# A fused text-token, attention and expert kernel: segment routing and chunk closing in another order, and the experts' second bias as a one-row matrix product

### Which function is being tuned?

```python
h = tok(x)                                   # layernorms, three convolutions, a projection to 64
h = concatenate([h, txt], axis=1)            # 128 + 77 = 205 tokens of 64 per batch
h = h + attn(layernorm(h))                   # gated linear attention, a scan in time
h = h + ffn(layernorm(h))

def ffn(x):
    gate_logits = x @ gate_w + gate_b
    topk_vals, topk_idx = top_k(gate_logits, 2)
    topk_w = softmax(topk_vals)
    h = relu(einsum('bsh,ehf->bsef', x, w1) + b1)          # 16 experts, 64 -> 128
    expert_out = einsum('bsef,efh->bseh', h, w2) + b2      # 128 -> 64; b2 is the second bias
    moe = sum(topk_w[..., None] * take(expert_out, topk_idx), axis=2)
    return layernorm(x + moe) * gamma + beta
```

### Which lines change?

Four things. The second bias no longer goes over VectorE: TensorE starts each result with a product of one row of ones and one row of the bias, 256 columns wide, and the second products accumulate on it; ScalarE's eviction is then the final result. The last segment is routed in turn 18 instead of at the start of turn 19, and scattered at that turn's end. In the regular turns `count` goes ahead of the third convolution instead of behind it, and `assign` directly behind `take_offsets`. `close_last` and the store of a chunk go to the start of the next turn (`FINISH`), while the turns before 20 keep only `close_first` in the middle; the load of the residual stream moves behind the store.

```diff
 plan():
-                if c < len(chunks) and c in gathered_at and gathered_at[c] < (t, pos):
+                if c < len(chunks) and c in gathered_at and gathered_at[c] < (t, pos) and (pos or t > NG + 3):
                     closes[t, pos] = c
+                    finishes[(t, pos) if t > NG + 3 else (t + 1, 0)] = c
-                    while room > 1 and seg_scatter < len(segs) and (segs[seg_scatter].routed, 1 if t < NG + 3 else 0) <= (t, gap):
+                    while room > 1 and seg_scatter < len(segs) and (segs[seg_scatter].routed - (segs[seg_scatter].routed == NG + 3),
+                                                                    3 if segs[seg_scatter].routed == NG + 3 else 1) <= (t, gap):
+        def routed_at(t, last):
+            return [s for s in SEGS if (s.routed == t + 1 == NG + 3 if last else s.routed == t < NG + 3)]
 sync:
-                if (t, 1) in CLOSE and (t, 0) not in CLOSE:
-                    load_stream(CLOSE[t, 1])          # was between places 2 and 3
+                if (t, 0) in FINISH:                  # between places 4 and 5
+                    store_chunk(FINISH[t, 0])
+                expert_rows(t, 5)
                 if on(t + 1):
                     load_x(t + 1)
+                if (t, 1) in CLOSE:
+                    load_stream(CLOSE[t, 1])
 vector:
-            def bias_results(t, k):
-                for q in RESULTS_AT.get(places(t, k), ()):
-                    dve.wait_ge(expert_result_copied, q + 1)
-                    o = o_tiles[q % ORING]
-                    dve.tensor_tensor(o[:, :, :], o[:, :, :], experts[WHICH[q]][:, :, 192:256], ALU.add).then_inc(expert_result_ready, 1)
-                for s in routed_at(t, True):          # was first in the turn (t = 19)
-                    choose(s)
-                    take_offsets(s)
-                    assign(s)
...
+                if (t, 0) in FINISH:
+                    close_last(FINISH[t, 0])
                 for s in routed_at(t, False):
                     take_offsets(s)
+                    assign(s)
...
+                for s in routed_at(t, True):          # now in turn 18, take_offsets and assign a little later
+                    choose(s)
 scalar, evict():
-                        act.activation(o_tiles[...], tile[:, 0, 256:512], ACT.Copy).then_inc(expert_result_copied, 1)
+                        act.activation(o_tiles[...], tile[:, 0, 256:512], ACT.Copy).then_inc(expert_result_ready, 1)
 tensor, expert_steps():
                     if result is not None:
+                        pe.matmul(tile[:, 0, 256:512].rearrange("p (n f) -> p n f", n=4), all_ones[0:1, :],
+                                  experts[WHICH[result]][0:1, :, 192:256], start=True, stop=False)
                         pe.wait_ge(hidden_ready, result + 1)
                         for n in range(4):
                             mm = pe.matmul(tile[:, 0, 256 + 64 * n:320 + 64 * n], hid[result % 2][:, n, :],
-                                           experts[WHICH[result]][:, n, 128:192], start=True, stop=True)
+                                           experts[WHICH[result]][:, n, 128:192], start=False, stop=(n == 3))
 tensor, the turn:
-                for s in routed_at(t, True):          # was first in the turn (t = 19)
-                    count(s)
                 expert_steps(t, 4)
+                for s in routed_at(t, False):
+                    count(s)
                 if on(t):
                     conv(1, t, 2)
-                for s in routed_at(t, False):
-                    count(s)
...
                 expert_steps(t, 10)
+                for s in routed_at(t, True):          # now in turn 18
+                    count(s)
```

More of the change, by code:

```diff
@@ L57, in plan @@
     steps, at_place, step_place, out_place, open_from = [], {}, {}, {}, {}
-    moves, closes, gathered_at, closed_at = {}, {}, {}, {}
+    moves, closes, finishes, gathered_at, closed_at = {}, {}, {}, {}, {}
     scatter_left = {s.no: s.width for s in segs}
@@ L165, in plan @@
     places = (at_place, moved, act_weights, results)
-    return segs, chunks, seg_of_slot, steps, places, moves, closes, (which, before, shared), buffer, open_from, t
+    return segs, chunks, seg_of_slot, steps, places, moves, (closes, finishes), (which, before, shared), buffer, open_from, t
 WRING, MORE = 4, 8
@@ L277, in build @@
         QR = 4 * 128
-        SEGS, CHUNKS, SEG_OF, STEPS, AT, MOVES, CLOSE, (WHICH, BEFORE, SHARED), BUFFER, OPEN_FROM, TURNS = plan(SIZES, NG)
+        SEGS, CHUNKS, SEG_OF, STEPS, AT, MOVES, (CLOSE, FINISH), (WHICH, BEFORE, SHARED), BUFFER, OPEN_FROM, TURNS = plan(SIZES, NG)
         STEPS_AT, MOVED_AT, ACT_WEIGHTS_AT, RESULTS_AT = AT
@@ L373, in build @@
         expert_product_done = sem("expert_product_done")
-        expert_result_copied = sem("expert_result_copied")
         expert_result_ready = sem("expert_result_ready")
@@ L436, in gains @@
             return table[k][:, :].rearrange("p (w j) -> p w j", w=w).unsqueeze(2).to_broadcast([128, w, GB, J])
-        SEQ = (("ct_late",), ("c10", 0, relu_done[1], 3, 1), ("m0",), ("turned", 2, turned_result_copied, 1, 1),
+        SEQ = (("c10", 0, relu_done[1], 3, 1), ("m0",), ("turned", 2, turned_result_copied, 1, 1),
                ("hacc0", 3, attention_out_ready, 2, 1), ("m1",), ("hacc1", 3, attention_out_ready, 2, 2), ("m2",),
                ("tok", 2, tokens_ready, 2, 2), ("c11", 0, relu_done[1], 3, 2), ("m3",), ("ms", 3, act_step_done, 0, 0),
-               ("cx1", 2, act_step_done, 0, 0), ("m4",), ("c12", 0, relu_done[1], 3, 3), ("ct",), ("var1", 2, act_step_done, 0, 0),
+               ("cx1", 2, act_step_done, 0, 0), ("m4",), ("ct",), ("c12", 0, relu_done[1], 3, 3), ("var1", 2, act_step_done, 0, 0),
                ("cx3", 3, act_step_done, 0, 0), ("m5",), ("c30", 1, relu_done[3], 2, 1), ("var3", 3, act_step_done, 0, 0), ("m6",),
@@ L448, in build @@
                ("v", 2, values_ready, 1, 1), ("q", 2, queries_ready, 1, 1), ("o", 2, act_step_done, 0, 0), ("c20", 0, relu_done[2], 2, 1), ("m9",),
-               ("sc0", 2, masked_scores_ready, 4, 1), ("sc1", 2, masked_scores_ready, 4, 2), ("m10",),
+               ("sc0", 2, masked_scores_ready, 4, 1), ("sc1", 2, masked_scores_ready, 4, 2), ("m10",), ("ct_last",),
                ("sc2", 2, masked_scores_ready, 4, 3), ("sc3", 2, masked_scores_ready, 4, 4),
@@ L470, in build @@
                         if o_ is not None:
-                            place("step", k, expert_result_copied, o_ + 1)
+                            place("step", k, expert_result_ready, o_ + 1)
                         elif h_ is not None:
@@ L475, in build @@
                             place("step", k, turned_tile_copied, x_ + 1)
[L476 to L479, removed]
+                elif name in ("ct", "ct_last"):
+                    for s in routed_at(t, name == "ct_last"):
+                        place("ct", s.no, offsets_read, s.no + 1)
                 else:
@@ L494, in on @@
             return 0 <= g < NG
-        def routed_at(t, late):
-            return [s for s in SEGS if s.routed == t and late == (t >= NG + 3)]
         def wait(eng, s, count):
@@ L679, in _ @@
                     zero_rows()
-                for k in (0, 1, 2):
+                for k in (0, 1, 2, 3, 4):
                     expert_rows(t, k)
-                if (t, 1) in CLOSE and (t, 0) not in CLOSE:
-                    load_stream(CLOSE[t, 1])
-                for k in (3, 4, 5):
-                    expert_rows(t, k)
+                if (t, 0) in FINISH:
+                    store_chunk(FINISH[t, 0])
+                expert_rows(t, 5)
                 if on(t + 1):
                     load_x(t + 1)
[L688 to L693, removed]
+                if (t, 1) in CLOSE:
+                    load_stream(CLOSE[t, 1])
+                for k in (6, 7):
+                    expert_rows(t, k)
                 if on(t - 1):
@@ L705, in _ @@
                     load_rows(s)
-                if (t, 1) in CLOSE and on(t):
-                    store_chunk(CLOSE[t, 1])
                 expert_rows(t, 11)
-                if (t, 1) in CLOSE and not on(t):
-                    store_chunk(CLOSE[t, 1])
+                if (t, 1) in FINISH:
+                    store_chunk(FINISH[t, 1])
                 if (t + 1, 0) in CLOSE:
@@ L1005, in _ @@
                     combine(t - 3, 0)
-                bias_results(t, 0)
                 if on(t - 1):
@@ L1010, in _ @@
                     combine(t - 3, 1)
-                bias_results(t, 1)
-                bias_results(t, 2)
                 for s in routed_at(t, False):
@@ L1016, in _ @@
                     close_first(CLOSE[t, 0])
+                if (t, 0) in FINISH:
+                    close_last(FINISH[t, 0])
                 if on(t - 3):
                     residual(t - 3)
-                bias_results(t, 3)
                 for s in routed_at(t, False):
                     take_offsets(s)
+                    assign(s)
```

(28 more changed lines are left out.)

### What does the profiler show before the change?

How to read it: one execution, slowest core, us unless ns; L and a number is a source line. 1 busy time by engine, 2 the same in 40 slices (tenths; PEclk the granted TensorE clock), 3 DMA queues, 4 the chain that set the end, 5 groups by cost and what they waited for, 6 DMA issues and landing times.

```text
span 2154.4 us, 33123 instructions
## 1 busy us (share of the span) xinstructions
PE 1801.7 (84%) x9872; PEld 1063.0 (49%) x9872; DVE 1404.6 (65%) x3080; ACT 1227.4 (57%) x2741; POOL 1137.8 (53%) x1036
## 2 busy tenths in 40 slices
PE   3689889899999989998999898989899978763750
PEld 1234444455555555555555555555555555552640
DVE  3343666747487877878787869696958665644052
ACT  2335575648475757676676666676766665441320
POOL 2120111706465757575766657575757476365744
PEclk9899899879799999999999999989999786765555
DMA  4000010224344444444445444454444445564731
GB/s 162 15 18 18 1 46 1 71 81 131 97 134 121 132 119 120 118 133 119 136 114 139 122 128 125 113 137 125 135 121 123 133 128 150 141 176 131 220 76 45
DMA packets 330963, 234.59 MB, mean 109 GB/s; under 512 B 122848, under 2 KB 315232, under 8 KB 330656
## 3 DMA queue, kind: packets, MB, share of 16 engines
q1 hardware_dynamic: 295352, 199.49, 33.3%
q0 software_dynamic: 26624, 26.93, 5.1%
q10 hardware_dynamic: 8808, 6.05, 1.1%
HBM read 169.67 MB, written 62.66 MB: 108 GB/s over the span
## 4 chain that ended last, share of the span: by engine, by line
POOL 45%; issue 37%; DVE 6%; PE 5%; SPq 3%; DMA 2%; ACT 2%; POOLq 0%; ACTq 0%; DVEq 0%
POOL xs_dram L1444 20%; POOL got L1461 15%; POOL act L1391 8%; PE conv_bank L1505 2%; POOL res L1391 2%; SPq L558 1%; SPq L559 1%; ACT x_room L1104 1%; PE double L1616 1%; DVE stats L751 1%; PE double L1605 1%; DVE full L768 0%; DVE full L769 0%; DMA x_tile<-xs_dram 0%; DMA x_room<-in_x 0%
## 5 line engine op out<-in xcount | busy, mean ns | idle before, releaser
L1505 PE MATMUL conv_bank<-act,w_hi 128*128 128x512 f16 x2400 | 746.5, 393 | 61.5 <-POOL act L1391 44.8
L1444 POOL DMA_INDIRECT xs_dram<-rows,slot x416 | 479.7, 1153 | 145.6 <-issue 145.6
L1391 POOL TENSOR_TENSOR act<-full,act 128x512 f16<-128x512 f32 x128 | 199.3, 1582 | 627.5 <-ACT act L1111 627.5
L1461 POOL DMA_INDIRECT got<-es_dram,slot x390 | 384.4, 986 | 180.4 <-issue 116.5
L1505 PE MATMUL conv_bank<-act,w_lo 128*128 128x512 f16 x1200 | 469.6, 391 | 0.0
L1505 PEld LDWEIGHTS conv_bank<-act,w_hi 128*128 128x128 f16 x2400 | 237.4, 101 | 363.8 <-issue 101.0
L1505 PEld LDWEIGHTS conv_bank<-act,w_lo 128*128 128x128 f16 x1200 | 119.9, 100 | 155.2 <-issue 17.5
L1247 ACT ACTIVATE xT<-double 128x256 f32<-128x256 f32 x176 | 66.6, 378 | 225.3 <-PE double L1616 188.8
L1616 PE MATMUL double<-expert,hid 128*128 128x64 f32 x1216 | 174.6, 293 | 5.6 <-ACT hid L1251 5.6
L1251 ACT ACTIVATE hid<-double,expert 128x128 f32<-128x128 f32 x608 | 172.2, 372 | 6.5 <-issue 4.0
L1616 PEld LDWEIGHTS double<-expert,hid 128*128 128x128 f32 x1216 | 168.3, 214 | 8.4 <-issue 6.1
(11 more groups left out here) (264 smaller groups left out, 3503.8 us busy)
## 6 DMA issues: line engine op xcount, KB each, us to landing
expert<-in_experts SPq DMA_DIRECT2D x598, 128.5 KB
x_tile<-xs_dram SPq DMA_DIRECT2D x176, 128.0 KB
es_dram<-o_tile SPq DMA_DIRECT2D x176, 128.0 KB
x_room<-in_x SPq DMA_DIRECT2D x16, 768.0 KB, 4.5
stream<-tok_dram SPq DMA_DIRECT2D x16, 768.0 KB
tok_dram<-tm SPq DMA_DIRECT2D x15, 576.0 KB
xs_dram<-rows,slot POOLq DMA_INDIRECT x416
got<-es_dram,slot POOLq DMA_INDIRECT x390
```

The costliest lines, as they stand in the source:

```text
L1391: last = pool.tensor_tensor(halves(k, 1)[:, w], full_of(k)[:, w], halves(k, 0)[:, w], ALU.subtract)
L1444: pool.indirect_dma_start(xs_dram[s.no % XR], bass.IndirectOffsetOnAxis(ap=slot[0:p, s.no % GR, m, col:col + 1], axis=0), rows[0:p, rows_a ...
L1461: pool.indirect_dma_start(got[BUFFER[c]][0:p, col - first, m, :], None, es_dram[s.no % ER][0:s.slots * QR], bass.IndirectOffsetOnAxis(ap=s ...
L1505: mm = pe.matmul(dst, wt[k][:, o:o + T], src[:, half, w_in, :, kh:kh + J], start=(n == 0), stop=(n == last_n))
```

### How fast was the old version?

| what | value |
|---|---|
| time, median of 3 runs | 2140.75 us (2133.32 to 2144.8) |
| profiled execution: time, span | 2156.11 us, 2154.4 us |
| busy over the span: PE, DVE, ACT, POOL | 1801.7, 1404.6, 1227.4, 1137.8 us |
| second bias on DVE (L956, first group of 152) | 479 ns each, 72.8 us; idle before them 106.6 us |
| last scatters of the chain of waits (L1444) | from 1980.45 to 2013.71 us |
| last ScalarE relu, then the last store of results in the chain | 2082.50 (1.14 us), 2099.13 us |
| last gathers of the chain (L1461), end of the span | 2102.99 to 2133.95, 2154.4 us |

### What did the forecast say?

TensorE was taken to set the pace in regular turns, which add about 0; the tail's -20 - 15 - 15 + 20 = -30 us gave 2111 us, range 2080 to 2142.

### Faster or slower?

Slower: a run takes 2.3% more time than it did.

| kernel | median, us | ratio to before, 95% interval |
|---|---|---|
| before | 2140.18 | |
| changed | 2189.31 (2188.27 to 2190.05) | 1.0233 [1.0215, 1.0251] |

A forecast was written before the change was run, and what follows sets the result against it.

The forecast's parts named there:

- VectorE is released and its late masks no longer hold TensorE: Regular turns: VectorE loses eleven additions, 5.3 us, and most of its 5.6 us count wait; TensorE's 4.9 us mask wait vanishes.
- A product costs 0.5 us at the full clock and 0.95 us at half of it: TensorE's bias product: two instructions of 256 columns per result, eleven results a turn, 5.5 us.
- A regular turn stays near 112 us: Regular turns: added product time against the vanished mask wait, 0 within 1.5 us a turn, about 0 in sum.
- The tail gains 50 us and pays 20: After routing in turn 18: -20 earlier steps, -15 store, -15 scatter and gathers not queuing, +20 for 24 half-clock steps.
- The last store of results: Behind the last relu: its delay of about 15 us, from VectorE closing a chunk before adding the bias, goes away.
- The other side: Regular turns: late masks not really holding them, 5.5 us in each of twelve paid, 66 against 30, 2177 us; slower 0.10.

### Why was the prediction wrong?

The kernel became slower, 2189.31 us after 2140.18, because the second bias now takes time on TensorE, the engine that has none to spare. With the product left out (and the bias with it) the new order took 2099.95 us, so the product costs 89 us; with the bias added by VectorE in the same order it took 2150.05 us. Moving the bias to TensorE in the old order, with nothing else changed, gave 2198.34 us. The clock is not the cause: TensorE's mean granted clock was 0.882 to 0.886 in the four runs of the changed kernel and 0.865 to 0.881 in those of the old one. The prediction said 2111 us, with 2080 to 2142 as the range.

Where forecast and measurement part can be read from the profiled executions: 30 us less were forecast, and they differ by 32 us the other way. The start of a group's counting products on TensorE serves as a mark. From that of group 14 to the end the old kernel took 247.5 us and the changed one 255.9: the tail became 8 us longer, where it was to become 30 shorter. Nine regular turns cost 14 us instead of 0. The three turns between, which the sum did not have, cost some 13. The tail is the largest miss, and the product is not most of it: with neither product nor addition the new order still took 244.3 us there, 3 less than the old kernel, where gains of 50 had been forecast. So two steps failed, the gains of the tail and the price of the product.

- **VectorE is released and its late masks no longer hold TensorE.** Right: that wait, 43.9 us in nine turns before, is gone from the list, and VectorE's wait for the counts fell from 50.1 to 2.0 us.
- **A product costs 0.5 us at the full clock and 0.95 us at half of it.** This failed. It was scaled by columns from products of 410 columns, four of which take 1.62 us. Measured, the pair takes 0.63 us and the whole step grows from 1.76 to 2.58 us, 0.82 more; at half the clock the pair takes 1.15 us and the step grows from 4.04 to 5.50 us, 1.46 more. The columns are part of the price only: with 64 columns instead of 256 the pair still takes 0.36 us and the kernel 2138.48 us, so a quarter of the columns keeps 38.5 of the 89 us (2138.48 - 2099.95). That remainder does not go with the columns; that it is the loading of two more sets of weights was not tried by itself. The Trainium skill says in TensorE: Matmul & The Clock Gate, section LDWEIGHTS (loading the stationary operand), that the time of a weight load goes by the number of columns and not by the contraction length. The trace agrees: in the regular turns of the changed kernel, loading one row of 128 ones took 183 ns on average, loading 128 rows of the hidden tile 197 ns.
- **A regular turn stays near 112 us.** It became 114.1 us after 112.5, nearly as forecast, and partly by luck. The forecast set 5.5 us for eleven products against 4.9 us that the release brings. The new order without any bias took 108.6 us a turn, so the release and the new order brought 3.9, and the product took 5.5 net (114.1 - 108.6): the figure of the forecast, though eleven steps grew by 9.0 us (11 x 0.82), because part of that went into idle time. From the kernel before to the changed one TensorE's idle time fell by 6.0 us a turn (from 15.1 to 3.0 in two turns) and its work grew by 7.7, at a granted clock of 0.95 before and 0.98 after; at the same clock it would have grown by more. Over nine turns the difference is 14 us, not 0. VectorE's additions take only 2.0 us a turn (110.6 us with them).
- **Three turns were left out of the sum.** While the groups run out, from the middle of turn 15 to that of turn 18, the expert steps go on as before, partly at a lower clock (0.78 granted on average in the changed kernel). From the counting of group 11 to that of group 14 the new order took 319.4 us with the product and 299.6 without any bias; the old order took 320.6 with the product and 300.0 with VectorE's additions. So the product costs some 20 us there. The changed kernel loses some 13 of them against the old one (319.4 - 300.0, less the 6.6 us of a convolution part that stands between these marks in the new order only).
- **The tail gains 50 us and pays 20.** This failed most: none of the gains came as forecast. The last segment is routed earlier in the order of the work, and its counts do follow its logits by 23 us instead of 42, but the logits were themselves 21 us late by then, so its scatter ended at 2018.8 us after 2013.7. The steps then run at 5.50 us each; since waits take up part of that, the product costs 12 us in the tail (255.9 - 244.3) and not 20. The closing of chunk 13 moved ahead of evictions on ScalarE; with the bias on VectorE the step chain stood 15.7 us for it, and in the new order without a bias closing that chunk one turn later gave 2084.97 us instead of 2099.95. In the changed kernel ScalarE waits 7.3 us there. The last store of results, which was to come about 15 us earlier behind the last relu, gained 3: SyncE issues it behind the store of chunk 14, whose root ScalarE takes only after the last eviction, so it went out 10 us after that eviction (2130.12 and 2119.75 us), and from TensorE's last product to the end it takes 66.7 us as against 68.7.
- **The other side.** The prediction named 2177 us for slower, by late masks that do not really hold a turn. The price was near, the reason was not: the masks did hold it, and the product more than filled what they left.

That the order alone took 2150.05 us, not the 2085 to 2125 I expected of it, is explained in part: 15 us by the closing, which a run showed in the kernel without a bias. VectorE's additions cost 50 us in this order (2150.05 - 2099.95), of which nine regular turns hold 18 (2.0 us each); the rest was not taken apart. TensorE's granted clock was lower with the additions (0.877 with them, 0.888 without, in the profiled executions), and part of the 50 us may lie there; no run separates it.

### What carries over to other kernels?

Work moved to the busiest engine is paid there in full once the idle time that it fills is used up: compare the moved work with what the engine's own waits give back, by stage, and include the stages in which the clock is low. A wait that is removed gives back only what the next wait leaves: of 50 us booked for the tail 3 came even with the bias left out altogether, and 14 when one closing was moved back as well (244.3 and 233.8 us after 247.5). A one-row product is no small product; price it by a whole step of the nearest like instruction, loads and neighbours included, not by its columns. Before closing work is moved in an engine's fixed order, ask what that engine has behind it: a wait that used to stand behind the evictions can stand in front of them.

### What was not expected of the hardware?

A pair of float32 instructions over one row cost 0.63 us with 256 columns and 0.36 us with 64 at the full clock, 1.15 and 0.62 us at half of it: 0.27 us for 192 columns, and a remainder that does not go with the columns. The products behind the pair began later too: the second products followed the transposes' start after 0.99 us (0.36 + 0.63) instead of 0.27, and took 0.94 us instead of 0.84 in the steps shown. That they add to the bias already there is not the reason for the 0.94 us: in the run with 64 columns three of the four blocks started afresh, and they took 0.94 us too (1253.93 to 1254.87).
